# Two transformer layers on one core: the prologue's global maximum through matmuls, and three small jobs moved off ScalarE

## The diff under test

The global maximum no longer uses GpSimd's `partition_all_reduce`: TensorE multiplies the column of 128 maxima by the identity (`maxima_to_row`), VectorE reduces the row of one partition (`global_max`), TensorE spreads the result over the partitions with a matmul of ones (`max_to_partitions`), and `ffn_scales` reads it from PSUM. The rms scaling of quarters 2 and 3 and the three bias rows go from ScalarE to GpSimd, the output weights' copy to VectorE, and the copies `over_rms_T(3)` come between the third and the fourth group of four exponentials of step 0.

```diff
--- before.py
+++ after.py
@@ -9,7 +9,6 @@
 ALU = mybir.AluOpType
 ACT = mybir.ActivationFunctionType
 AX = mybir.AxisListType
-RMAX = bass.bass_isa.ReduceOp.max
 
 P = 128
 C = 128
@@ -163,6 +162,8 @@
         amax_ready, gmax_ready, fsc_ready, wabs_ready, tern_step, wqk_scaled, first_masked = (
             sem("amax_ready"), sem("gmax_ready"), sem("fsc_ready"), sem("wabs_ready"), sem("tern_step"),
             sem("wqk_scaled"), sem("first_masked"))
+        gmax_pe, xscp_ready, wo_ready, bin_ready = (
+            sem("gmax_pe"), sem("xscp_ready"), sem("wo_ready"), sem("bin_ready"))
         win_ready, ffx_ready = sem("win_ready"), sem("ffx_ready")
         q_done, kv_done = sem("q_done"), sem("kv_done")
         q_copied, v_copied, k_copied = sem("q_copied"), sem("v_copied"), sem("k_copied")
@@ -364,6 +365,22 @@
                 power(quarter(rqk, c).rearrange("p t k -> p (t k)"), quarter(ms, c).rearrange("p t k -> p (t k)"),
                       0, 2 * TQ).then_inc(rms_ready, 1)
 
+            def over_rms(c):
+
+                pool.wait_ge(rms_ready, c + 1)
+                pool.wait_ge(xscT_done, c - 1)
+                for k in (0, 1):
+                    pool.tensor_tensor(xsc[:, c % 2, :, k, :], x1[:, c * TQ:(c + 1) * TQ, :],
+                                       quarter(rqk, c)[:, :, k:k + 1].broadcast_to([P, TQ, C]),
+                                       ALU.mult).then_inc(xscp_ready, 1)
+
+            def bias_rows():
+
+                pool.wait_ge(wb_in, 16 * NWB)
+                bin_v = bin_nat[:].rearrange("p (h s d) -> p s d h", s=3, d=D1)
+                for s, scale in enumerate((D1 ** -0.5, 1.0, 1.0)):
+                    pool.tensor_scalar(bin_row[:, s], bin_v[:, s], scale, None, ALU.mult).then_inc(bin_ready, 1)
+
             def window(t, u):
 
 
@@ -386,7 +403,10 @@
             rstd_b(3)
             window(0, 0)
             rms(2)
+            over_rms(2)
+            bias_rows()
             rms(3)
+            over_rms(3)
 
             def step(t, u):
                 v = 1 - u
@@ -418,11 +438,6 @@
                                        ALU.subtract).then_inc(split_ready, 1)
                 if has(t):
                     normalize(1)
-                if isinstance(t, int) and t == 0:
-
-                    pool.wait_ge(amax_ready, NQ + 1)
-                    pool.partition_all_reduce(fsc[:, 6:7], fsc[:, 5:6], P, RMAX).then_inc(gmax_ready, 1)
-
 
             for t in range(4):
                 step(t, t % 2)
@@ -542,18 +557,12 @@
             ffn_normed(3)
 
             def last_weights():
-                act.wait_ge(pe_pro, 5)
-                copy(woT[:].rearrange("p a b -> p (a b)"), bank(4, 2), act_pro)
                 act.wait_ge(pe_pro, 6)
                 win_v = ps[:, 6, 0:3 * C].rearrange("p (h s d) -> p s d h", s=3, d=D1)
                 act.activation(w_inT[:, 0], win_v[:, 0], ACT.Identity, scale=D1 ** -0.5)
                 act.activation(w_inT[:, 1], win_v[:, 1], ACT.Identity)
                 act.activation(w_inT[:, 2], win_v[:, 2], ACT.Identity)
                 copy(w_outT[:], ps[:, 6, 3 * C:4 * C], act_pro)
-                bin_v = bin_nat[:].rearrange("p (h s d) -> p s d h", s=3, d=D1)
-                act.activation(bin_row[:, 0], bin_v[:, 0], ACT.Identity, scale=D1 ** -0.5)
-                act.activation(bin_row[:, 1], bin_v[:, 1], ACT.Identity)
-                copy(bin_row[:, 2], bin_v[:, 2], act_pro)
 
             def exps(t, u, a, b):
                 for s in range(a, b):
@@ -601,8 +610,6 @@
                         own.then_inc(v_copied, 1)
                 if isinstance(t, int) and t == 0:
                     over_rms_T(1)
-                    over_rms(2)
-                    over_rms(3)
                     over_rms_T(2)
                 if has(t, 1):
                     copy_pT(t - 1, 0)
@@ -644,10 +651,13 @@
                     exps(t, u, 4, 8).then_inc(exp_done, 1)
                 if isinstance(t, int) and t == 0:
                     last_weights()
+                if has(t):
+                    act.wait_ge(nmax_ready, t * 2 + 2)
+                    exps(t, u, 8, 12)
+                if isinstance(t, int) and t == 0:
                     over_rms_T(3)
                 if has(t):
-                    act.wait_ge(nmax_ready, t * 2 + 2)
-                    exps(t, u, 8, 16).then_inc(exp_done, 1)
+                    exps(t, u, 12, 16).then_inc(exp_done, 1)
                 early(t, T, 3, 4)
                 early(t, T + 1, 7)
 
@@ -788,13 +798,18 @@
 
             def ffn_scales():
 
-                dve.wait_ge(gmax_ready, 1)
-                dve.reciprocal(fsc[:, 7:8], fsc[:, 6:7]).then_inc(fsc_ready, 1)
-                dve.tensor_scalar(fsc[:, 13:14], fsc[:, 6:7], 1.0 / 128.0, None, ALU.mult).then_inc(fsc_ready, 1)
+                dve.wait_ge(gmax_pe, 2)
+                dve.reciprocal(fsc[:, 7:8], ps[:, 7, P:P + 1]).then_inc(fsc_ready, 1)
+                dve.tensor_scalar(fsc[:, 13:14], ps[:, 7, P:P + 1], 1.0 / 128.0, None, ALU.mult).then_inc(fsc_ready, 1)
                 dve.wait_ge(fsc_ready, 2)
                 dve.tensor_scalar(fsc[:, 8:9], fsc[:, 7:8], 128.0, None, ALU.mult).then_inc(fsc_ready, 1)
                 dve.tensor_tensor(fsc[:, 9:10], fsc[:, 13:14], fsc[:, 10:11], ALU.mult).then_inc(fsc_ready, 1)
                 dve.wait_ge(fsc_ready, 4)
+
+            def global_max():
+
+                dve.wait_ge(gmax_pe, 1)
+                dve.tensor_reduce(fsc[0:1, 6:7], ps[0:1, 7, 0:P], AX.X, ALU.max).then_inc(gmax_ready, 1)
 
             def ffn_input(t, u):
 
@@ -913,6 +928,7 @@
                     dve.wait_ge(mv_ready, (t - 2) * 2 + 1)
                     dve.tensor_scalar(mv3[:, u, 1:2], mv3[:, u, 1:2], 1e-5, None, ALU.add).then_inc(mv_ready, 1)
                 if isinstance(t, int) and t == 1:
+                    global_max()
                     ternary()
                 early(t, T, 2)
                 early(t, T + 1, 5)
@@ -942,6 +958,8 @@
                 if has(t):
                     row_max(t, u, 1)
                 if isinstance(t, int) and t == 0:
+                    dve.wait_ge(pe_pro, 5)
+                    dve.tensor_copy(woT[:].rearrange("p a b -> p (a b)"), bank(4, 2)).then_inc(wo_ready, 1)
                     ffn_max(3)
                     dve.wait_ge(amax_ready, NQ)
                     dve.tensor_reduce(fsc[:, 5:6], fsc[:, 1:5], AX.X, ALU.max).then_inc(amax_ready, 1)
@@ -1055,11 +1073,14 @@
                 last.then_inc(gx_done, 1)
 
             def over_rms(c):
-                pe.wait_ge(xsc_ready, c + 1)
+                if c < 2:
+                    pe.wait_ge(xsc_ready, c + 1)
+                else:
+                    pe.wait_ge(xscp_ready, 2 * (c - 1))
                 if c:
                     pe.wait_ge(xqk_ready, 2 * c)
                 if c == NQ - 1:
-                    pe.wait_ge(act_pro, 5)
+                    pe.wait_ge(wo_ready, 1)
                 for k in (0, 1):
                     for j in range(TQ):
                         last = pe.transpose(ps[:, 4 + k, j * P:(j + 1) * P], xsc[:, c % 2, j, k], ident[:])
@@ -1115,13 +1136,24 @@
 
             def sums_to_partitions():
 
-                pe.wait_ge(act_pro, 7)
+                pe.wait_ge(act_pro, 5)
+                pe.wait_ge(bin_ready, 3)
                 pe.wait_ge(wabs_ready, 1)
                 pe.matmul(ps[:, 6, 0:1], ones[:], fsc[:, 0:1], start=True, stop=True).then_inc(pe_pro, 1)
                 for i in range(3):
                     last = pe.matmul(ps[:, 6, 1 + i:2 + i], bin_row[:, i].rearrange("p d h -> p (d h)"),
                                      ones[0:1, 0:1], start=True, stop=True)
                 last.then_inc(pe_pro, 1)
+
+            def maxima_to_row():
+
+                pe.wait_ge(amax_ready, NQ + 1)
+                pe.matmul(ps[0:1, 7, 0:P], fsc[:, 5:6], ident[:], start=True, stop=True).then_inc(gmax_pe, 1)
+
+            def max_to_partitions():
+
+                pe.wait_ge(gmax_ready, 1)
+                pe.matmul(ps[:, 7, P:P + 1], ones[0:1, :], fsc[0:1, 6:7], start=True, stop=True).then_inc(gmax_pe, 1)
 
             def project(t, u):
 
@@ -1230,6 +1262,7 @@
                     if isinstance(t, int) and t == 1:
                         over_rms(NQ - 1)
                         sums_to_partitions()
+                        maxima_to_row()
                 if has(t, 2):
                     project_out(t - 2, u)
                 if isinstance(t, int) and t == 1:
@@ -1244,6 +1277,8 @@
                     scores(t, u, 0)
                 if has(t, 1):
                     values(t - 1, v, 0)
+                if isinstance(t, int) and t == 1:
+                    max_to_partitions()
                 early(t, T, 3)
                 if has(t, 1):
                     transpose_probs(t - 1, v, 1)
```

## The computation

```python
# layer 0, xn = layernorm(x)
xq = rmsnorm(xn @ wq.T, q_norm_w); xk = rmsnorm(xn @ wk.T, k_norm_w); xv = xn @ wv.T
att0 = softmax(xq xk^T / 8 + alibi bias, causal window of 64) @ xv @ wo.T     # 16 heads, 4 kv heads
x2   = layernorm(xn, eps=1e-3) * ln_gamma + ln_beta                             # "ffn" input
w_q  = clip(round(weight / (mean|weight| + 1e-5)), -1, 1)
gamma = max(|x2|)                                 # one maximum over ALL tokens and channels
ffn0 = clip(x2 * 128 / gamma) @ w_q * (gamma * mean|weight| / 128)
x = x + att0 + ffn0
# layer 1, xn = layernorm(x)
att1 = full softmax attention, 16 heads of 8 dims, with b_in and b_out
ffn1 = relu(xn @ W1[e] + b1[e]) @ W2[e] + b2[e]   # one expert e, chosen from mean(xn)
out = x + att1 + ffn1
```

## Baseline

| what | before |
|---|---|
| time, median of 3 runs | 886.16 us |
| profiled execution: time / span | 887.55 us / 885.7 us |
| TensorE matmul busy (share of the span) | 615.2 us (69%) |
| VectorE busy | 815.5 us (92%) |
| ScalarE busy | 790.2 us (89%) |
| GpSimd busy | 185.9 us (21%) |
| mean granted TensorE clock | 0.645 of full speed |
| ScalarE rms scalings (L499), 128x128 | 32, mean 393 ns |
| ScalarE bias rows (L554, L555, L475), 1x128 | 3, mean 500 ns, starts 50.76, 51.17, 51.58 us |
| ScalarE copy of the output weights, 128x1024, at 49.23 us | 1.01 us |
| ScalarE's exponentials of tile 0 (L560) | first at 46.15 us; last eight from 55.23 to 58.4 us |
| GpSimd multiplies 128x512 (L405) | 64, mean 1041 ns |
| GpSimd's powers for the rms (L341), third and fourth | 31.83 to 33.48 us, 35.76 to 37.40 us |

### Profiler output for the unedited kernel

The page is one execution under the profiler, slowest core; times in us unless marked ns, Lnnn a source line. Parts: engine busy times, 40 slices in busy tenths (PEclk is TensorE's granted clock), DMA queues, the critical chain, the costliest instruction groups (busy, mean ns, idle before and its releaser), DMA issues.

```text
span 885.7 us, 13630 instructions
## 1 busy us (share of the span) xinstructions
PE 615.2 (69%) x3255; PEld 314.0 (35%) x3255; DVE 815.5 (92%) x1161; ACT 790.2 (89%) x1868; POOL 185.9 (21%) x243
## 2 busy tenths in 40 slices
PE   5666999999985567666576666756667566666764
PEld 4555887788762112112121221212112121121211
DVE  6754999899997699999999999999999999999996
ACT  3773887787786699999999999999999999999997
POOL 4412544544551210101101011010110101101010
PEclk9987999999997555555555555555555555555555
DMA  6000104131142200000000000000000000000000
GB/s 173 1 1 1 28 16 62 27 50 25 43 64 62 37 9 19 2 21 3 18 12 9 21 0 21 12 9 21 0 21 12 9 21 0 21 12 9 21 0 6
DMA packets 58191, 19.84 MB, mean 22 GB/s; under 512 B 48183, under 2 KB 57788, under 8 KB 58044
## 3 DMA queue, kind: packets, MB, share of 16 engines
q1 hardware_dynamic: 58172, 19.62, 10.5%
HBM read 13.84 MB, written 5.77 MB: 22 GB/s over the span
## 4 chain that ended last, share of the span: by engine, by line
ACT 49%; issue 29%; PE 10%; DVE 7%; DMA 2%; SPq 1%; ACTq 1%; POOL 1%; DVEq 0%; POOLq 0%
ACT ps L578 33%; ACT sp L560 9%; DVE lnm L855 4%; PE ps L1182 2%; PE ps L1153 2%; PE ps L1165 2%; ACT xkT L668 2%; DMA kst<-scr_k 1%; PE ps L1134 1%; ACT pTs L475 1%; PE ps L1203 1%; DVE yTs L727 1%; ACT vs L475 1%; DVE st L699 1%; ACT sp L499 1%
## 5 line engine op out<-in xcount | busy, mean ns | idle before, releaser
L855 DVE TENSOR_REDUCE lnm<-ps 128x1024 f32 (+1 forms) x512 | 586.8, 1213 | 11.5 <-PE ps L1203 11.4
L578 ACT ACTIVATE ps<-ps,lnm 128x1024 f32<-128x1024 f32 x512 | 557.5, 1091 | 11.2 <-DVE lnm L855 7.8
L1203 PE MATMUL ps<-kst,xnT 48*128 48x512 bf16 x1024 | 302.2, 603 | 179.6 <-ACT ps L578 170.5
L1203 PEld LDWEIGHTS ps<-kst,xnT 48*128 48x128 bf16 x1024 | 52.1, 101 | 410.1 <-ACT ps L578 375.0
L444 POOL TENSOR_TENSOR fT<-fT,lnm 128x32 f32<-128x32 f32 x16 | 3.9, 246 | 471.0 <-ACT ps L578 471.0
L578 ACT ACTIVATION_READ_ACCUMULATOR ps<-ps,lnm (+1 forms) x512 | 102.3, 200 | 0.0
L560 ACT ACTIVATE sp<-sp,z 128x128 f32<-128x128 f32 x256 | 98.9, 393 | 1.9 <-DVE z L834 1.7
L405 POOL TENSOR_TENSOR sp<-sp,z 128x512 f32<-128x512 f32 x64 | 65.3, 1041 | 117.2 <-DVE z L843 117.2
L1304 PE MATMUL ps<-xkT 128*128 128x128 f32 x128 | 39.1, 461 | 15.5 <-ACT ps L578 15.5
L560 ACT ACTIVATION_READ_ACCUMULATOR sp<-sp,z 128x1 f32 x256 | 49.4, 193 | 0.0
L341 POOL TENSOR_TENSOR fT<-fT,cst 128x16 f32<-128x16 f32 x15 | 43.6, 2908 | 1.2
(11 more groups left out here) (158 smaller groups left out, 666.8 us busy)
## 6 DMA issues: line engine op xcount, KB each, us to landing
xnT<-scr_q SPq DMA_DIRECT2D x64, 96.0 KB, 2.4
scr_k<-parts SPq DMA_DIRECT2D x16, 96.0 KB, 1.9
scr_q<-parts SPq DMA_DIRECT2D x16, 96.0 KB, 2.0
kst<-scr_k SPq DMA_DIRECT2D x4, 384.0 KB
xs<-in_L_attn_x SPq DMA_DIRECT2D x4, 256.0 KB, 3.2
biasm<-in_alibi SPq DMA_DIRECT2D x1, 1024.0 KB, 5.3
scr_q<-parts SPq DMA_DIRECT2D x16, 64.0 KB, 1.8
kst<-scr_k SPq DMA_DIRECT2D x4, 256.0 KB
```

The costliest lines, as they stand in the source:

```text
L578: act.activation(bank(b, 2), bank(b, 2), ACT.Exp, bias=col(lnm), accum_out=col(lz)).then_inc(l_slots, 1)
L855: dve.tensor_reduce(lnm[:, bass.ds(t, 1), i:i + 1].rearrange("p a b -> p (a b)"), bank(b, 2), AX.X, ALU.max, negate=True).then_inc(l_max, 1)
L1203: last = pe.matmul(ps[:, b + n, :], qst[r:r + ROWS, h, :], kst[r:r + ROWS, c, h, :], start=True, stop=True)
```

## Measured

Faster: a run takes 1.6% less time than it did.

The changed kernel takes 872.3 us (median of 4 runs, 871.9 to 872.51) against 886.5 us for the kernel before in the same comparison (median of 4 runs, 885.91 to 888.07): ratio 0.9838, 95% interval 0.9825 to 0.985, a gain of 14.2 us. The profiled execution took 872.31 us with a span of 870.5 us; the spans of the two profiled executions differ by 15.2 us and not by 14.2, because that of the kernel before (887.55 us) was itself 1.05 us above the median.

The account below looks back on a forecast made before the run. The prediction took a serial chain to bound the prologue, the first 80 us, where the change acts. Its terms, 8.5 + 4 + 1 = 13.5 us gained, gave 872.6 us, range 868.5 to 877.5.

Parts of the forecast that it names:

- Both gaps belong to the one instruction: Prologue, GpSimd: the idle 5.48 us before and 7.02 us after the cross-partition maximum both come from that instruction.
- its rival: Prologue, GpSimd: gap behind the maximum belongs to what follows and stays; with the collision, 888 us; slower given 0.02.
- The projection then waits for the bias addition, 8.5 us back: Third tile's projection: waits for the second tile's last bias addition, near 65.6 us, about 8.5 us earlier than 74.08.
- some tenths: Prologue: cost claimed for the matmuls and small reductions that replace GpSimd's maximum.
- One microsecond for the clock behind it: Third tile's projection: shorter TensorE pause might allow 2.4 instead of 1.2 GHz; ScalarE then binds, so 1 us.
- Four microseconds from ScalarE's moves: First tile: exponentials start near 43.9 instead of 46.15 us, and the tile ends near 54.4 instead of 58.4: 4 us.
- GpSimd's wide operations would collide with VectorE's mean squares: Prologue: four wide GpSimd operations collide; part of the slower case, 2 us of new waits, 888 us; slower given 0.02.
- The gain should be carried to the end: After the prologue: tiles run as before, so the summed 13.5 us should last to the kernel's end.

## Review

### Why the prediction was right, and what in it was not

**The outcome and its main cause.** The forecast was 872.6 us (868.5 to 877.5), the measured time 872.3 us, from 886.5 us. The main cause is GpSimd's partition_all_reduce. In the kernel before, GpSimd stood still 5.48 us ahead of it and 7.02 us behind it, and the third tile's projection and after it ScalarE stood still with it. With the maximum alone taken through TensorE and VectorE, and all else as before, the kernel took 877.67 instead of 886.2 us: 8.5 us, the larger part of the gain. On top of the other changes it is worth 9.5 us (14.2 less 4.65). The other part is ScalarE's shorter list: with the moves alone and GpSimd's maximum kept the kernel took 881.55 us, 4.65 us less than before.

**Both gaps belong to the one instruction: right.** The prediction put both gaps down to the maximum and named as its rival that the one behind belongs to the next instructions. With the maximum alone replaced, the same next instruction (the window copy) followed the normalisation at once, at 60.58 us. With a second, unused maximum put early into the kernel before, both showed the gaps (5.91 and 7.90 us, 5.85 and 6.84 us) and the time rose to 896.14 us. The Trainium skill, page "GPSIMD Engine Reference", section 2.1 "Instruction dispatch", says that the first call to a freshly loaded kernel of GpSimd pays about 6 us that no instruction in the profile shows. The gap ahead agrees with that in size; but here the second use in the same execution paid as much as the first, and the gap behind, which is the longer one, is not in that sentence. Whether either is a load of code was not tested.

**The projection then waits for the bias addition, 8.5 us back: right.** The prediction read the end of the second tile's last bias addition, 65.6 us, as the next release. With the maximum alone replaced the projection started at 65.71 us, released by exactly that. The matmuls and the reduction that took the maximum's place cost 0.1 us on this chain, within the "some tenths" of the prediction.

**One microsecond for the clock behind it: right in mechanism, too small in size.** The third tile's projection took 2.02 us at the full clock instead of 3.79 us at half, and ScalarE then bound, as the prediction has it. What it left out is the next tile. In the kernel before TensorE came out of the stall behind ScalarE, and ScalarE's next copy of transposed probabilities waited 1.84 us for it; with the maximum alone replaced TensorE was ahead, and that wait was 0.23 us. At the fourth tile's value copy that kernel led by 10.66 us: 8.37 us from the projection's start and 2.29 us from this term, where the prediction has 8.5 and 1.

**Four microseconds from ScalarE's moves: right in mechanism, too small in size.** The prediction let the first exponentials start at 43.9 us (measured 43.70) and the first tile's end at about 54.4 us, 4 us earlier. Measured: 51.5 us, 6.8 us earlier. The term was mis-sized because the second projection was left at the half clock that it had before (granted clock 0.50 from 46 to 49 us). The kernel before:

```profile
46.40 1.94 PE L1106 MATMUL ps<-ident,yTs 128*128 128x128 f32 x8 [2.29 <-ACT xkT L475]
...
48.98 3.48 PE L1134 MATMUL ps<-xqf,wqT 128*128 128x128 f32 x16
...
54.26 0.60 ACT L475 ACTIVATE xqf<-ps 128x512 f32<-128x512 f32 x1 [2.18 <-PE ps L1065]
```

TensorE paused 2.29 us behind the scalings, ran its next matmuls at half clock, and ScalarE waited 2.18 us for the last transposes. If all of this only starts 2.25 us earlier, ScalarE copies the transposes from about 52.0 to 53.0 us, and the four exponentials that are left (1.55 us) end near 54.5 us, which is about the prediction's 54.4. With the scalings alone moved to GpSimd TensorE paused 1.27 us, until 43.89 us, kept the full clock, and the same projection ran from 45.23 us in 1.95 us; ScalarE's copy of the last transposes no longer waited:

```profile
49.57 0.57 ACT L487 ACTIVATE xqf<-ps 128x512 f32<-128x512 f32 x1
```

That alone ended the tile's exponentials 4.7 us earlier: 2.4 us by the earlier start and 2.2 us by the wait that went with the half clock. Bias rows, output weights and the new order gave 2.0 us more. The Trainium skill, page "TensorE: Matmul & The Clock Gate", section "What's actually happening", says that the clock gate goes by how busy TensorE has been lately; the trace agrees here, with 1.00 from 46 to 49 us behind the shorter pause instead of 0.50 behind the longer one.

**GpSimd's wide operations would collide with VectorE's mean squares: did not happen.** The last eight mean squares took 1.79 us in both kernels, 33.47 to 35.26 us after and 33.70 to 35.48 us before, with two GpSimd multiplications over them (2.05 us in all, from 33.33 us) in the changed kernel and none before.

**The gain should be carried to the end: wrong by 2 us, and this hid the other errors.** At the fourth tile the changed kernel was ahead by 17.34 us, not 13.5: 6.84 us from ScalarE's moves (4 predicted), 8.22 us up to the third projection's start (8.5) and 2.28 us from there on (1). At the end of the span it was ahead by 15.2. Up to the last step of layer 0 the lead stayed at 17.15 us. Then TensorE's clock fell. TensorE's timeline there, of the kernel before:

```profile
267.03 1.08 PE L1182 MATMUL ps<-pTs,vs 128*64 128x256 f32 x8 [0.72 <-ACT pTs L475]
268.05 0.94 PE L1262 MATMUL ps<-xn1T,w_inT 128*128 128x128 f32 x6
...
271.23 2.02 PE L1197 MATMUL ps<-woT,yTs 128*128 128x128 f32 x16 [1.93 <-DVE rem L959]
...
276.90 1.16 PE L1262 MATMUL ps<-xn1T,w_inT 128*128 128x128 f32 x6 [0.46 <-ACT xn1T L622]
```

and of the changed kernel:

```profile
249.88 1.08 PE L1214 MATMUL ps<-pTs,vs 128*64 128x256 f32 x8 [0.72 <-ACT pTs L490]
250.89 0.94 PE L1297 MATMUL ps<-xn1T,w_inT 128*128 128x128 f32 x6
...
254.08 3.62 PE L1229 MATMUL ps<-woT,yTs 128*128 128x128 f32 x16 [1.93 <-DVE rem L977]
...
261.34 1.65 PE L1297 MATMUL ps<-xn1T,w_inT 128*128 128x128 f32 x6 [0.46 <-ACT xn1T L629]
```

Up to the start of the output projection these rows of the changed kernel are those of before minus 17.15 or 17.16 us: the same work, the same pauses (1.93 us ahead of that projection). But the projection takes 3.62 instead of 2.02 us, and the layer's last projections, which start 15.56 us ahead, take 1.65 instead of 1.16 us. The granted clock from 254 to 258 us was 0.57, and 1.00 from 271 to 275 us in the kernel before, whose clock fell too, but behind that projection (0.81 from 275 to 279 us). The work behind them waits for both: of the lead of 17.15 us 15.56 are left at the start of the layer's last projections, and about 15.1 at their end. With the maximum alone the same projection took 3.60 us, and the lead shrank from 10.66 to 8.9 us; with the scalings alone it took 2.02 us, and the lead shrank only from 5.10 to 4.8 us. The remaining 1.05 us between the 15.2 us of the spans and the 14.2 us of the medians is the kernel before's profiled execution, above its own median. So it was partly luck that the forecast gain of 13.5 us fell so close to the measured 14.2 us: terms that were 3.8 us too small met 3.1 us that the prediction did not have.

### What to carry to other kernels

A partition_all_reduce on GpSimd cost over thirty times its busy time: read the idle time on both sides of such an instruction, marked as issue, and count it for every use (both uses paid here). A global maximum through two matmuls and a one-row reduction cost 1.03 us of busy time and about 0.1 us on the chain here, where that instruction held GpSimd for 12.9 us. When work is moved off an engine that TensorE waits for, look for two gains: the shorter wait, and the clock that TensorE may keep (2.4 and 2.2 us for the scalings here). A lead won early is not the gain at the end; look at the places where the rest waits for TensorE, such as the last step of a pipeline, and at the clock there in both traces.

### What the hardware showed that was not expected

- partition_all_reduce cost its gaps at both uses: 5.91 us ahead and 7.90 us behind the first, 5.85 and 6.84 us around the second, in one execution, for 0.38 us each shown as busy.
- The granted clock fell under the same sequence of matmuls and pauses in one kernel and not in another. With the whole change, and with the maximum alone, the last output projection of layer 0 ran at the lower level (3.62 and 3.60 us, granted clock 0.57 around the former); in the kernel before, with the scalings alone, and with the early second maximum it ran at the full one (2.02 us each); with the moves alone it was between (2.66 us), and there the projection of the step before was already slow (3.21 us). What decides it is not in these traces. The fall is worth about 2 us in a kernel of 880. The four times of the kernel with the maximum alone lie up to 3.3 us apart (875.75 to 879.0); the profiled one, with the slow projection, is among the longer (878.63). The mean granted clock of these four points the same way (0.645 and 0.643 in the two longer, 0.648 in the two shorter), but it is weak evidence: in the kernel before 0.640 went with 887.14 us and 0.641 with 885.65 us. That the fall makes their difference is therefore not shown.
